# Layer norms on GpSimd in an attention stream: issued in pieces, behind spreads and splits; one MLP job moved

## The chip, the cores and the metric

One core of a Trainium2 chip runs the whole kernel. The metric is the device time of one execution in microseconds (us), shown as the median of several runs. TensorE (PE), VectorE (DVE), ScalarE (ACT), GpSimd (POOL) and SyncE (SP, which issues DMAs) each work through their own list of instructions in order and meet at semaphores.

## The reference

Four transformer layers on x (4, 256, 256) with a context of the same shape. Layer 0 is one attention with a norm behind it, layer 1 is a block of three norms, two attentions and an MLP, and layers 2 and 3 are blocks of 16 heads of 128 each. The change lies in layers 0 and 1:

```
# layer 0                              # layer 1
o = attention(x, ctx, mask0)           h1 = ln1(x)
x = x + o @ Wo + bo                    x = x + self_attention(h1) @ w_ao + b_ao
x = (x - mean) * rsqrt(var + 1e-6)     h2 = ln2(x)
x = x * gamma + beta                   x = x + cross_attention(h2, ctx) @ w_co + b_co
                                       h3 = ln3(x)
                                       x = x + gelu(h3 @ w1 + b1) @ w2 + b2
```

All matrix products but the scores and the values are made of three passes over operands that are split in a high and a low part.

## The kernel before

Layers 0 and 1 are one *stream* of 256 units (a few heads of one batch element b in one attention a). Attention a = 0 is layer 0 with 32 units for each b, a = 1 and 2 are the two attentions of layer 1 with 16 each. A loop over *steps* s stands in each engine's program, and in it each engine does its part of several units: PE makes the scores of units s and s + 1 (`scores`, L698, at even s), the transposes of unit s - 2 (L769) and the products with v of units up to s - 5 (L717); DVE adds the mask and takes the row maximum of unit s (L1138; one step later where it also multiplies by a mask, L1147); ACT takes the exponential of unit s - 3 (L845) and copies transposes out of PSUM (L835), a part of which DVE copies (L1131). A step is a place in each engine's list and no clock: what ties the engines together is the semaphores alone, and with them a ring of four score banks and one of six buffers W.

Work between the units hangs on the tables `due["pe"]`, `due["v"]`, `due["a"]`, `due["p"]` by step; `put` appends to them and `place` finds a free step for a PE job. In an engine's list, jobs of one step follow the order in which they were put. For each half of a batch element's heads, `ob`, there are the reciprocal of the sums on DVE (`recip`), its spreading over columns on POOL (`spread`, writes `rspread`, L961), the transposes of that on PE (`rx`, L781), a product on DVE (`of`), and a split in high and low part on ACT and POOL (`oh`, `ol`, L967). The output product `o` on PE (L676) needs both halves.

Behind each `o` comes a norm. DVE adds x (L1070) and takes means and variances (`moments`, L1074 to L1078). POOL makes 1/sqrt in `root`: two instructions and three Newton turns of four, each 128x2, and each waiting for the one ahead of it (L916 to L929). For a = 0 the norm of layer 0 itself follows on X (L985 to L993, one subtract and multiply per row tile, then gamma, then beta), DVE takes statistics again (`moments2`), and POOL makes a second `root` and `normalise`s into `xn` (L940, two row tiles), adds a bias to X (`bias_x`, L901) and sometimes prepares a mask. For a = 1 and 2 there is one norm. PE then transposes `xn` (job `h`, L636), DVE, ACT and POOL write it as `h_hi` and `h_lo` (L1039, L816, L897), and jobs `q`, `k` and `v` use it, whose splits on POOL are L897 too.

All of a norm on POOL stood in one step, NORM_AT, and the second one five steps later; h stood 12 steps behind o for a = 0 and 7 for the others:

```
st = place(("h", a + 1, b), so + (12 if a == 0 else 7))
put("p", s, "norm", a, b)
put("v", s + 5, "moments2", a, b)
put("p", s + 5, "norm2", a, b)
```

At the end of the stream stands layer 1's MLP, in two halves of 512 rows: eight jobs `w1` (`up`, L737) with a gelu on ACT (L880) and a split on DVE each (L1177, L1179), then two jobs `w2` (`down`, L752), which wait for all eight splits. The last norm's h, of b = 3, stands between the halves. Layers 2 and 3 begin at 576 us with code of their own, which the change leaves alone.

Of the kernel before, what the change touches and what calls it, by code (L numbers as in the profile page):

```python
# [71 lines left out]
def program(nc, io):  # L72
# [338 lines left out]
    MLP_W2 = {0: [270, 271], 1: [287, 288]}  # L411
# [75 lines left out]
    NORMS = sorted((s, w[0], w[1], w[2]) for s, ws in due["p"].items() for w in ws if w[0] in ("norm", "norm2"))  # L487
# [6 lines left out]
    for s in range(STEPS):  # L494
        for w in due["p"].get(s, ()):
# [3 lines left out]
            elif w[0] == "norm2" or w[0] == "norm" and w[1] > 0:  # L499
# [6 lines left out]
    with nc.Block() as block:  # L506

        @block.sync
        def _(sp):
# [23 lines left out]
            def stacks(n):  # L533
# [3 lines left out]
                for kind in "kq":  # L537
# [78 lines left out]
        def _(t):  # L616
            def misc(j):
# [6 lines left out]
                if kind in "cxh":  # L624
# [4 lines left out]
                    else:  # L629
                        t.wait_ge(xn_pool, LN_I[a, b] + 1)  # L630
# [110 lines left out]
            def down(h, r2):  # L741
                t.wait_ge(mw_lo, 4)
                t.wait_ge(g_ready, (h + 1) * FT)
                t.wait_ge(ring_free, mlp_order.index(("w2", h, r2)) - 3)
                ps = mlp_bank(("w2", h, r2))
                for r in range(2):
# [3 lines left out]
                    for f in range(FT):  # L750
                        for lhs, rhs in hi_passes(gs_hi[:, f, c], gs_lo[:, f, c], mw2h[:, f, :], mw2l[:, f, :]):
# [132 lines left out]
        def _(p):  # L884
# [26 lines left out]
            def root(which, a, b, eps):  # L911
# [3 lines left out]
                p.wait_ge(mom_ready, NORM_I[which, a, b] + 1)  # L915
                nc.gpsimd.tensor_scalar(vareps[:, r], moments[:, r, 1], eps, None, ALU.add).then_inc(p_step, 1)  # L916
                p.wait_ge(p_step, k + 1)
                nc.gpsimd.tensor_scalar(rstd[:, r].bitcast(I32), vareps[:, r].bitcast(I32), -0.5, float(RSQRT_SEED),
                                        ALU.mult, ALU.add).then_inc(p_step, 1)
                k += 2  # L920
                for _ in range(NEWTON):
                    p.wait_ge(p_step, k)
                    nc.gpsimd.tensor_tensor(newt[:, r], rstd[:, r], rstd[:, r], ALU.mult).then_inc(p_step, 1)
                    p.wait_ge(p_step, k + 1)
                    nc.gpsimd.tensor_tensor(newt[:, r], newt[:, r], vareps[:, r], ALU.mult).then_inc(p_step, 1)
                    p.wait_ge(p_step, k + 2)
                    nc.gpsimd.tensor_scalar(newt[:, r], newt[:, r], -0.5, 1.5, ALU.mult, ALU.add).then_inc(p_step, 1)
                    p.wait_ge(p_step, k + 3)
                    nc.gpsimd.tensor_tensor(rstd[:, r], rstd[:, r], newt[:, r], ALU.mult).then_inc(p_step, 1)  # L929
                    k += 4  # L930
                p.wait_ge(p_step, k)

            def normalise(a, b):

                li = LN_I[a + 1, b]
                if li >= 2:
                    p.wait_ge(misc_full, MI[H_ORDER[li - 2]] + 1)
                for r in range(2):
                    rt = 2 * b + r
                    x = nc.gpsimd.tensor_scalar(xn[:, li % 2, r, :], X[:, rt, :], moments[:, rt, 0:1], rstd[:, rt:rt + 1],  # L940
                                                ALU.subtract, ALU.mult)
                x.then_inc(xn_pool, 1)
# [10 lines left out]
            for s in range(STEPS):  # L953
                for w in due["p"].get(s, ()):
# [24 lines left out]
                    elif w[0] == "norm":  # L979
                        _, a, b = w  # L980
                        root("norm", a, b, 1e-6 if a == 0 else 1e-5)
                        if a == 0:
                            for r in range(2):
                                rt = 2 * b + r
                                x = nc.gpsimd.tensor_scalar(X[:, rt, :], X[:, rt, :], moments[:, rt, 0:1], rstd[:, rt:rt + 1],  # L985
                                                            ALU.subtract, ALU.mult)
                            xr = X[:, 2 * b:2 * b + 2, :]
                            x.then_inc(post_step, 1)
                            p.wait_ge(post_step, 2 * b + 1)
                            nc.gpsimd.tensor_tensor(xr, xr, gb_rows[:, 0:1, :].to_broadcast([P, 2, D]),  # L990
                                                    ALU.mult).then_inc(post_step, 1)
                            p.wait_ge(post_step, 2 * b + 2)
                            nc.gpsimd.tensor_tensor(xr, xr, gb_rows[:, 1:2, :].to_broadcast([P, 2, D]),  # L993
                                                    ALU.add).then_inc(x_ready, 1)
                        else:
                            normalise(a, b)
                            p.wait_ge(xn_pool, LN_I[a + 1, b] + 1)
                            bias_x(a + 1, b)
                            if a == 1 and b == 0:
                                mask_prep(2, 0)  # L1000
                    elif w[0] == "norm2":
                        _, a, b = w
# [1120 lines left out]
```

## Time and profile before

| | us |
|---|---|
| median of 3 runs | 2074.53 (2074.42 to 2077.73) |
| the profiled execution's own time | 2075.54 |
| its span in the profile | 2073.6 |
| stream with its MLP | 0 to 576 of the span |
| TensorE busy, whole span | 1862.0 (90%) |
| mean granted clock | 0.957 of full speed |

Times in the views are microseconds from the start of the span. The view by stretch gives each engine's busy time in a stretch that one chooses, the clock that TensorE was granted there (1.00 is 2.4 GHz, half of it 1.2 GHz) and what DMA did. The view of waits sums the idle time ahead of an instruction by what ended it. A wait shown for "issue" is one for which the profile has no single releaser. In the timeline, several equal instructions in a row are one line with their count.

### The profile page before, as it was taken

Reading aid. Unit: us, or ns where it says so; the run is one execution under the profiler, and the core shown is the slowest. Engines: PE = TensorE matmul, PEld = TensorE weight load, DVE = VectorE, ACT = ScalarE, POOL = GpSimd, SP = SyncE. Lnnn points to the kernel's source line nnn. Section 1 sums busy time; section 2 is a strip of 40 time slices with the busy share of each in tenths; the row PEclk is TensorE's granted clock in tenths of the full one; section 3 lists DMA queues with packets and bytes.
Section 4 is the critical chain, followed back from the end, with each engine's and each line's share of the span. In section 5 each row is a group of like instructions: output and inputs, shape, how many; then the busy total and the mean of one; then the engine's idle time right before and its main releaser. Section 6 shows DMA issues by size and latency. Waiting matters only on the chain.

```text
span 2073.6 us, 42402 instructions
## 1 busy us (share of the span) xinstructions
PE 1862.0 (90%) x13166; PEld 1595.3 (77%) x13166; DVE 1393.3 (67%) x3687; ACT 1250.6 (60%) x3399; POOL 745.6 (36%) x1062
## 2 busy tenths in 40 slices
PE   6887777877879999989999997899999989999978
PEld 5655455655769998878999985789899878988967
DVE  5876688987456666666666666566666666666664
ACT  5866687988246656646666553266666556666631
POOL 4423445345134333333333332143333333333330
PEclk8988898998999999999999998999999999999989
DMA  6212032350011000100010001000100001001000
GB/s 180 57 47 61 16 79 49 85 149 1 1 59 42 21 20 29 32 21 21 21 41 20 20 26 44 17 22 21 41 20 20 27 23 35 21 20 40 6 1 21
DMA packets 65300, 76.70 MB, mean 37 GB/s; under 512 B 6777, under 2 KB 52089, under 8 KB 65146
## 3 DMA queue, kind: packets, MB, share of 16 engines
q1 hardware_dynamic: 64458, 74.09, 12.5%
q8 instruction: 76, 1.25, 0.2%
q14 instruction: 78, 0.64, 0.1%
q10 hardware_dynamic: 688, 0.73, 0.1%
HBM read 48.58 MB, written 1.05 MB: 24 GB/s over the span
## 4 chain that ended last, share of the span: by engine, by line
PE 59%; DVE 5%; ACT 4%; issue 3%; DVEq 0%; POOL 0%; ACTq 0%
PE PS L1596 17%; PE PS L1612 9%; PE PS L1625 9%; PE PS L1534 8%; PE PS L1509 7%; PE PS L1523 4%; PE PS L1230 2%; PE PS L1582 1%; DVE vr_lo L1907 1%; ACT hf L1247 1%; ACT vr_hi L1705 1%; DVE gb_lo L1271 1%; DVE nmaxb L1939 1%; PE PS L1630 1%; DVE pT_lo L1918 0%
## 5 line engine op out<-in xcount | busy, mean ns | idle before, releaser
L1727 ACT ACTIVATE shared<-PS,nmaxb 128x257 f32<-128x257 f32 x512 | 238.8, 473 | 78.4 <-DVE nmaxb L1939 78.1
L845 ACT ACTIVATE W<-W,nmax 128x256 f32<-128x256 f32 x512 | 254.9, 503 | 26.2 <-DVE nmax L1138 25.9
L1819 POOL TENSOR_TENSOR shared<-shared,rsb 128x512 f32<-128x512 f32 x256 | 267.0, 1043 | 0.0
L1817 POOL TENSOR_TENSOR p_key<-shared,rsb 128x2 f32 (+1 forms) x256 | 49.7, 194 | 556.0 <-DVE rsb L1944 556.0
L1713 ACT ACTIVATE pT_hi<-PS 128x512 fp32r<-128x512 f32 x256 | 153.3, 599 | 159.3 <-PE PS L1523 158.1
L769 PE MATMUL PS<-ident,W 128*128 128x128 f32 x1024 | 179.8, 305 | 69.7 <-ACT W L845 31.3
L769 PEld LDWEIGHTS PS<-ident,W 128*128 128x128 f32 x1024 | 122.0, 153 | 117.7 <-issue 51.4
L1918 DVE TENSOR_TENSOR pT_lo<-PS,pT_hi 128x512 fp32r<-128x512 f32 x256 | 175.0, 684 | 23.0 <-ACT pT_hi L1713 23.0
L1939 DVE TENSOR_REDUCE nmaxb<-PS 128x2 f32<-128x514 f32 x256 | 175.6, 686 | 6.8 <-PE PS L1509 6.7
L1612 PE MATMUL PS<-pT_hi,vr_hi 128*128 128x256 f32 x512 | 156.3, 305 | 12.7 <-DVE vr_lo L1907 9.7
L1625 PE MATMUL PS<-wo_h,oT_hi 128*128 128x256 f32 x512 | 154.1, 301 | 13.2 <-DVE hf L1887 13.2
L1534 PE MATMUL PS<-wv_h,ctx_hi 128*128 128x256 f32 x512 | 147.9, 289 | 11.4 <-DVE vr_lo L1907 7.5
L1523 PE MATMUL PS<-ident,shared 128*128 128x128 f32 x1024 | 153.9, 273 | 3.8 <-POOL shared L1819 1.9
L1509 PE MATMUL PS<-kT_hi,qT_hi 128*128 128x258 f32 x512 | 149.3, 292 | 6.8 <-DVE qT_lo L1902 6.5
L1902 DVE SCALAR_TENSOR_TENSOR qT_lo<-PS,bc,qT_hi 128x512 fp32r<-128x512 f32 x128 | 96.2, 751 | 82.0 <-ACT qT_hi L1701 82.0
L1705 ACT ACTIVATE vr_hi<-PS 128x512 fp32r<-128x512 f32 x128 | 76.4, 597 | 117.8 <-PE PS L1534 117.8
L1509 PE MATMUL PS<-kT_lo,qT_hi 128*128 128x258 f32 x512 | 144.9, 283 | 0.0
L1534 PE MATMUL PS<-wv_h,ctx_lo 128*128 128x256 f32 x512 | 144.6, 282 | 0.0
L1625 PE MATMUL PS<-wo_l,oT_hi 128*128 128x256 f32 x512 | 144.5, 282 | 0.0
L1625 PE MATMUL PS<-wo_h,oT_lo 128*128 128x256 f32 x512 | 144.4, 282 | 0.0
L1612 PE MATMUL PS<-pT_lo,vr_hi 128*128 128x256 f32 x512 | 144.3, 282 | 0.0
L1612 PE MATMUL PS<-pT_hi,vr_lo 128*128 128x256 f32 x512 | 144.3, 282 | 0.0
(259 smaller groups left out, 5930.0 us busy)
## 6 DMA issues: line engine op xcount, KB each, us to landing
k_st<-k_hl SPq DMA_DIRECT2D x96, 128.0 KB, 2.7
q_st<-q_hl SPq DMA_DIRECT2D x96, 128.0 KB, 2.6
stage_k<-in_wk SPq DMA_DIRECT2D x32, 256.0 KB, 3.5
stage_v<-in_wv SPq DMA_DIRECT2D x32, 256.0 KB, 4.4
stage_q<-in_wq SPq DMA_DIRECT2D x32, 256.0 KB, 4.1
stage_o<-in_wo SPq DMA_DIRECT2D x32, 256.0 KB, 2.7
mst<-in_w SPq DMA_DIRECT2D x4, 1024.0 KB, 6.4
mws<-in_s_w SPq DMA_DIRECT2D x2, 1024.0 KB, 6.2
```

Of the source, the lines that this page charges most:

```text
L769: mm = nc.tensor.transpose(turn_bank(w)[:, tt * S + qt * P:tt * S + (qt + 1) * P], W[:, i % 6, qt * S + tt * P:qt * S + (tt + 1) * P], ide ...
L845: e = nc.scalar.activation(W[:, i % 6, qt * S:(qt + 1) * S], W[:, i % 6, qt * S:(qt + 1) * S], ACT.Exp, bias=nmax[:, i % 4, qt:qt + 1], sc ...
L1509: mm = nc.tensor.matmul(PS[:, 2 * (s % 2) + qt, 0:KC], lhs, rhs, start=(i == 0), stop=(i == 2))
L1523: mm = nc.tensor.transpose(PS[:, 4, tt * S + qt * P:tt * S + (qt + 1) * P], pb[:, s % 4, qt, tt * P:(tt + 1) * P], ident[:])
L1534: mm = nc.tensor.matmul(ps[:, r * S:(r + 1) * S], lhs, rhs, start=(i == 0), stop=(i == 5))
L1596: mm = nc.tensor.matmul(ps, lhs, rhs, start=(i == 0), stop=(i == 5))
L1612: mm = nc.tensor.matmul(ps[:, r * S:(r + 1) * S], lhs, rhs, start=(i == 0), stop=(i == 5))
L1625: mm = nc.tensor.matmul(ps[:, r * D:(r + 1) * D], lhs, rhs, start=(i == 0), stop=(i == 5 and not with_key))
L1727: e = nc.scalar.activation(pb[:, sl, qt, 0:S + 1], PS[:, 2 * (s % 2) + qt, 0:S + 1], ACT.Exp, bias=nmaxb[:, sl, qt:qt + 1], accum_out=sumb ...
L1819: nc.gpsimd.tensor_tensor(pb[:, sl, :, 0:S], pb[:, sl, :, 0:S], rsb[:, sl, :].unsqueeze(2).to_broadcast([P, 2, S]), ALU.mult).then_inc(nor ...
L1918: nc.vector.tensor_tensor(pT[1][:, s % 4, :], PS[:, 4, :], pT[0][:, s % 4, :].bitcast(F32), ALU.subtract).then_inc(pt_lo, 1)
L1939: nc.vector.tensor_reduce(nmaxb[:, sl, :], PS[:, 2 * (s % 2):2 * (s % 2) + 2, 0:S + 1], AX.X, ALU.max, negate=True).then_inc(max_done, 1)
```

## The change

The norms on POOL become pieces of one step each: three pieces for the Newton turns (the first with the two instructions ahead of them), then, for layer 0's own norm, one piece for each row tile, one for gamma and one for beta (seven in all), and for the others one for each row tile and one for the bias (six). Within a step, POOL's jobs are sorted: spreads, then `ol`, splits and weight splits, then the pieces, then the MLP's weight splits. `moments2` and `norm2` stand 8 instead of 5 steps behind the first norm, and `h` 16 instead of 12 steps (a = 0) or 8 instead of 7 steps behind `o`. The PE jobs q, k, v and o around them find other steps by `place`. `xn` has a semaphore count per row tile. SP copies q's stacks ahead of k's where q is split first. In the MLP's first half the second `w2` moves from step 271 to 275, behind `h` of b = 3, and `down` waits for each of the eight splits just ahead of its first use. No computation is added or left out.

```diff
-            st = place(("h", a + 1, b), so + (12 if a == 0 else 7))
+            st = place(("h", a + 1, b), so + (16 if a == 0 else 8))
...
-        put("p", s, "norm", a, b)
+        for i in range(7 if a == 0 else 6):
+            put("p", s + i, "norm", a, b, i)
         if a == 0:
-            put("v", s + 5, "moments2", a, b)
-            put("p", s + 5, "norm2", a, b)
+            put("v", s + 8, "moments2", a, b)
+            for i in range(6):
+                put("p", s + 8 + i, "norm2", a, b, i)
...
-    MLP_W2 = {0: [270, 271], 1: [287, 288]}
+    MLP_W2 = {0: [270, 275], 1: [287, 288]}
...
+    for ws in due["p"].values():
+        ws.sort(key=lambda w: ("spread", "ol", "split", "wsplit", "norm", "norm2", "mwsplit").index(w[0]))
...
-                for kind in "kq":
+                for kind in "kq" if SI["k", a, b] < SI["q", a, b] else "qk":
...
-                        t.wait_ge(xn_pool, LN_I[a, b] + 1)
+                        t.wait_ge(xn_pool, 2 * LN_I[a, b] + 2)
...
-                t.wait_ge(g_ready, (h + 1) * FT)
...
                     for f in range(FT):
+                        if r2 == 0 and r == 0:
+                            t.wait_ge(g_ready, h * FT + f + 1)
...
-            def normalise(a, b):
+            def normalise(which, a, b, r):
...
+                p.wait_ge(p_step, (NORM_I[which, a, b] + 1) * NORM_STEPS)
...
+                        which, a, b, i = w
+                        if i < 3:
+                            root(which, a, b, i)
+                        elif which == "norm" and a == 0:
+                            post_norm(b, i)
+                        elif i < 5:
+                            normalise(which, a, b, i - 3)
                         else:
+                            p.wait_ge(xn_pool, 2 * LN_I[a + 1, b] + 2)
                             bias_x(a + 1, b)
```

GpSimd before, where the second norm of b = 0 ends: two rows of the last Newton turn, `xn`, the bias, then the spread of ob 2 (`rspread`), which was due at step 50, two steps behind the norm's step, and `ol` of the same ob.

```order
L927 TENSOR_SCALAR newt<-newt 128x2
L929 TENSOR_TENSOR rstd<-rstd,newt 128x2
L940 TENSOR_SCALAR xn<-X,moments,rstd 128x256 x2
L901 TENSOR_TENSOR X<-X,bo_rows 128x512
L961 COPY rspread<-rsum 128x256
L967 TENSOR_TENSOR o_lo<-of_sb,o_hi 128x256
L897 TENSOR_TENSOR h_lo<-hf,h_hi 128x2x256
```

And now (the changed kernel has line numbers of its own: spread L981, `ol` L987, `xn` L961): the end of the first norm of b = 0 with the spread behind it, and then the end of the second norm.

```order
L945 TENSOR_SCALAR X<-X,moments,rstd 128x256 x2
L949 TENSOR_TENSOR X<-X,gb_rows 128x512
L952 TENSOR_TENSOR X<-X,gb_rows 128x512
L981 COPY rspread<-rsum 128x256
L924 TENSOR_SCALAR vareps<-moments 128x2
L927 TENSOR_SCALAR rstd<-vareps 128x2
```

```order
L935 TENSOR_SCALAR newt<-newt 128x2
L937 TENSOR_TENSOR rstd<-rstd,newt 128x2
L961 TENSOR_SCALAR xn<-X,moments,rstd 128x256
L987 TENSOR_TENSOR o_lo<-of_sb,o_hi 128x256
L961 TENSOR_SCALAR xn<-X,moments,rstd 128x256
L908 TENSOR_TENSOR X<-X,bo_rows 128x512
L904 TENSOR_TENSOR h_lo<-hf,h_hi 128x2x256
```

The spread has moved from behind the whole second norm to ahead of it, and `ol` from behind the norm to between the two row tiles of `xn`.

TensorE before, between the halves of the MLP: the last rows of the second `w2`, the transposes of the last norm's `xn`, and the first of the second half's `w1`.

```order
L752 MATMUL PS<-mw2h,gs_hi 128x256
L752 MATMUL PS<-mw2l,gs_hi 128x256
L752 MATMUL PS<-mw2h,gs_lo 128x256
L636 MATMUL PS<-ident,xn 128x128 x4
L737 MATMUL PS<-h_hi,mw1h 128x512
L737 MATMUL PS<-h_lo,mw1h 128x512
```

And now, where L759 is `w2` and L642 the transposes:

```order
L759 MATMUL PS<-mw2h,gs_hi 128x256
L759 MATMUL PS<-mw2l,gs_hi 128x256
L759 MATMUL PS<-mw2h,gs_lo 128x256
L642 MATMUL PS<-ident,xn 128x128 x4
L759 MATMUL PS<-mw2h,gs_hi 128x256
L759 MATMUL PS<-mw2l,gs_hi 128x256
```

The transposes stand between the first and the second `w2`, so 48 matmuls stand between them and the second half's first `w1`.

## Rows read from the trace of the kernel before

**Rows 1.** Busy time by stretch: start:end, us, engines' busy us (instructions), granted clock, DMA share, GB/s.
```profile
73.21:96.78 23.57, 20.33 (x187) 13.81 (x186) 19.87 (x94) 21.52 (x77) 6.00 (x16) 1.00 0.40 101
96.78:133.03 36.25, 27.15 (x194) 17.67 (x193) 21.70 (x97) 22.15 (x76) 18.04 (x30) 0.76 0.01 3
133.03:157.44 24.41, 20.46 (x187) 13.86 (x187) 20.57 (x95) 20.06 (x74) 3.44 (x14) 1.00 0.37 96
157.44:193.95 36.51, 27.30 (x191) 18.09 (x190) 21.99 (x97) 22.15 (x76) 16.79 (x29) 0.77 0.02 5
193.95:219.38 25.43, 21.98 (x189) 14.60 (x188) 19.87 (x92) 19.95 (x74) 3.45 (x14) 0.93 0.44 120
219.38:256.26 36.88, 24.79 (x191) 16.69 (x190) 21.98 (x97) 22.04 (x76) 18.78 (x30) 0.81 0.02 5
...
283.73:355.03 71.30, 53.56 (x423) 37.97 (x422) 56.13 (x233) 55.91 (x180) 37.73 (x71) 0.85 0.22 57
355.03:444.38 89.35, 75.72 (x661) 55.07 (x660) 83.48 (x346) 81.62 (x266) 40.54 (x62) 0.96 0.32 81
444.38:513.20 68.82, 50.07 (x393) 33.58 (x393) 55.54 (x234) 59.20 (x186) 38.27 (x68) 0.86 0.27 78
513.20:576.00 62.80, 54.45 (x324) 47.69 (x322) 26.32 (x58) 14.71 (x23) 11.82 (x21) 0.91 0.00 1
```

**Rows 2.** The same view, score matmuls (L698) alone, in two of these stretches.
```profile
73.20:96.77 23.57, 4.01 (x32) 2.37 (x32) 1.00 0.40 101
96.77:133.02 36.25, 4.89 (x32) 2.98 (x32) 0.76 0.01 2
```

**Rows 3.** Waits between 25 and 520 us: waiter <- releaser: total us, times, longest.
```profile
POOL o_lo L967 <- ACT o_hi L862: 65.6, 18, 7.1
...
PE PS L781 <- POOL rspread L961: 22.1, 7, 6.1
...
DVE stats L1074 <- issue: 11.4, 4, 3.3
...
POOL q_hl L897 <- ACT q_hl L816: 28.6, 8, 7.6
```

**Rows 4.** Timeline, 92 to 113 us: start, us, engine, line, [idle before <-releaser].
```profile
93.57 0.23 POOL L916 TENSOR_SCALAR vareps<-moments 128x2 f32<-128x2 f32 x1 [2.37 <-DVE moments L1078]
...
101.40 1.26 POOL L993 TENSOR_TENSOR X<-X,gb_rows 128x512 f32<-128x512 f32 x1
...
102.70 0.42 DVE L1074 BATCH_NORM_STATS2 stats<-X 128x6 f32<-128x256 f32 x1 [3.30 <-issue]
...
103.97 0.23 POOL L916 TENSOR_SCALAR vareps<-moments 128x2 f32<-128x2 f32 x1
...
105.65 0.35 DVE L1155 RECIPROCAL rsum<-sums 128x32 f32<-128x32 f32 x1
...
107.92 2.44 POOL L940 TENSOR_SCALAR xn<-X,moments,rstd 128x256 f32<-128x256 f32 x2
...
111.65 0.40 POOL L961 COPY rspread<-rsum 128x256 f32<-128x256 f32 x1
...
112.19 0.66 PE L781 MATMUL PS<-ident,rspread 128*128 128x128 f32 x2 [2.34 <-POOL rspread L961]
```

**Rows 5.** Timeline of the MLP at the stream's end, GpSimd (POOL).
```profile
526.38 0.30 POOL L916 TENSOR_SCALAR vareps<-moments 128x2 f32<-128x2 f32 x1 [6.63 <-DVE moments L1078]
...
532.02 2.44 POOL L940 TENSOR_SCALAR xn<-X,moments,rstd 128x256 f32<-128x256 f32 x2
```

**Rows 6.** Timeline of the same MLP, TensorE (PE).
```profile
529.74 0.36 PE L752 MATMUL PS<-mw2h,gs_hi 128*128 128x256 f32 x1 [2.01 <-issue]
...
542.82 0.60 PE L636 MATMUL PS<-ident,xn 128*128 128x128 f32 x4
...
546.52 0.50 PE L737 MATMUL PS<-h_hi,mw1h 128*128 128x512 f32 x1 [3.10 <-POOL h_lo L897]
...
561.54 0.49 PE L752 MATMUL PS<-mw2h,gs_hi 128*128 128x256 f32 x1 [2.01 <-issue]
```

More of the change, by code:

```diff
@@ L486, in program @@
     LN_I = {j[1:]: i for i, j in enumerate(H_ORDER)}
-    NORMS = sorted((s, w[0], w[1], w[2]) for s, ws in due["p"].items() for w in ws if w[0] in ("norm", "norm2"))
+    for ws in due["p"].values():
+        ws.sort(key=lambda w: ("spread", "ol", "split", "wsplit", "norm", "norm2", "mwsplit").index(w[0]))
+    PIECES = [w for s in sorted(due["p"]) for w in due["p"][s] if w[0] in ("norm", "norm2")]
+    NORMS = [(s, w[0], w[1], w[2]) for s in sorted(due["p"]) for w in due["p"][s] if w[0] in ("norm", "norm2") and w[3] == 0]
+    assert PIECES == [w + (i,) for _, *w in NORMS for w in [tuple(w)] for i in range(7 if w == ("norm", 0, w[2]) else 6)]
     NORM_I = {(w, a, b): i for i, (s, w, a, b) in enumerate(NORMS)}
@@ L498, in program @@
                     XB_I[0, b] = len(XB_I)
-            elif w[0] == "norm2" or w[0] == "norm" and w[1] > 0:
+            elif (w[0] == "norm2" or w[0] == "norm" and w[1] > 0) and w[3] == 5:
                 XB_I[w[1] + 1, w[2]] = len(XB_I)
@@ L909, in mask_prep, with root @@
                                         ALU.mult).then_inc(ma_ready, 1)
-            def root(which, a, b, eps):
+            def root(which, a, b, i):
                 r = slice(2 * b, 2 * b + 2)
                 k = NORM_I[which, a, b] * NORM_STEPS
-                p.wait_ge(mom_ready, NORM_I[which, a, b] + 1)
-                nc.gpsimd.tensor_scalar(vareps[:, r], moments[:, r, 1], eps, None, ALU.add).then_inc(p_step, 1)
-                p.wait_ge(p_step, k + 1)
[L918 to L931, printed above, removed]
@@ L933, in normalise @@
-            def normalise(a, b):
+                if i == 0:
+                    p.wait_ge(mom_ready, NORM_I[which, a, b] + 1)
+                    nc.gpsimd.tensor_scalar(vareps[:, r], moments[:, r, 1], 1e-6 if (which, a) == ("norm", 0) else 1e-5, None,
+                                            ALU.add).then_inc(p_step, 1)
+                    p.wait_ge(p_step, k + 1)
+                    nc.gpsimd.tensor_scalar(rstd[:, r].bitcast(I32), vareps[:, r].bitcast(I32), -0.5, float(RSQRT_SEED),
+                                            ALU.mult, ALU.add).then_inc(p_step, 1)
@@ new lines, in root, with post_norm @@
+                nc.gpsimd.tensor_tensor(rstd[:, r], rstd[:, r], newt[:, r], ALU.mult).then_inc(p_step, 1)
+            def post_norm(b, i):
+                xr = X[:, 2 * b:2 * b + 2, :]
+                if i < 5:
+                    rt = 2 * b + i - 3
+                    p.wait_ge(p_step, (NORM_I["norm", 0, b] + 1) * NORM_STEPS)
+                    nc.gpsimd.tensor_scalar(X[:, rt, :], X[:, rt, :], moments[:, rt, 0:1], rstd[:, rt:rt + 1], ALU.subtract,
+                                            ALU.mult).then_inc(post_step, 1)
+                elif i == 5:
+                    p.wait_ge(post_step, 3 * b + 2)
+                    nc.gpsimd.tensor_tensor(xr, xr, gb_rows[:, 0:1, :].to_broadcast([P, 2, D]), ALU.mult).then_inc(post_step, 1)
+                else:
+                    p.wait_ge(post_step, 3 * b + 3)
+                    nc.gpsimd.tensor_tensor(xr, xr, gb_rows[:, 1:2, :].to_broadcast([P, 2, D]), ALU.add).then_inc(x_ready, 1)
@@ L935, in normalise @@
+            def normalise(which, a, b, r):
                 li = LN_I[a + 1, b]
-                if li >= 2:
+                rt = 2 * b + r
+                p.wait_ge(p_step, (NORM_I[which, a, b] + 1) * NORM_STEPS)
+                if li >= 2 and r == 0:
                     p.wait_ge(misc_full, MI[H_ORDER[li - 2]] + 1)
[L938 to L941, printed above, removed]
```

41 lines of the change are left out of this document (13 added, 28 removed).

## The prediction

> **What bounds the kernel now.** The chain of waits on the page starts at 576 us and holds nothing of the stream, so I read the view by stretch first, on stretches of 16 steps that I cut at the starts of score matmuls. Two of them with the scores alone show that both hold 32 score matmuls, which is 16 steps, though one takes 23.57 us and the other 36.25 [rows 2]. That pattern repeats three times in layer 0: 23.57, 24.41 and 25.43 us without a norm, 36.25, 36.51 and 36.88 with one [rows 1]. The busy time of DVE and ACT is nearly the same in both kinds (19.9 to 22.2 us): the long ones hold no more work, they hold waits, and TensorE's granted clock falls in them from 0.93 to 1.00 to 0.76 to 0.81. In layer 1 the norms of the first 32 steps give 71.30 us, where the clean 48 steps behind them take 89.35, so 59.6 for 32.
>
> The timeline of one such place, b = 0, says what is late [rows 4]. POOL starts the first norm at 93.57 and ends it at 102.66. DVE, whose second statistics stand only five steps behind, sits idle for 3.30 us until then. POOL then splits a weight and starts the second root at 103.97. The reciprocal for the next spread starts at 105.65 and takes 0.35, so the spread could run at 106.0, but the whole second norm stands ahead of it in POOL's list, and it runs at 111.65. PE waits for it (2.34 us, and longer at other places), and everything behind stops: the four-bank and six-buffer rings let no engine run on. The list of waits has the same: 22.1 us of PE for the spread in seven waits, 11.4 of DVE ahead of statistics in four [rows 3].
>
> At the end of the stream the MLP has three waits of PE: 2.01 us ahead of each half's first `w2` and 3.10 us ahead of the second half's `w1` [rows 6].
>
> **The change, part by part.** The pieces add no instruction on POOL and take none away. A step is no clock, so a piece runs as soon as the one ahead of it is through; what changes is who stands between.
>
> *Spread ahead of the second norm, statistics three steps later.* In the example the spread now stands directly behind the first norm. Its input would be there soon after DVE passes step 50, so it can run at about 103 instead of 111.65. DVE was free at 99.40 (102.70 less 3.30); three more steps at 23.57 / 16 = 1.47 us bring it to 103.8, past the first norm's end at 102.66. So neither wait should be left. What then sets the pace is ACT, with PE and DVE close behind, as in the short stretches. There the busiest engine is 21.5, 20.6 and 22.0 us busy in 23.57, 24.41 and 25.43, 87%; the long ones hold 22.1 of ACT, so I take 22.1 / 0.87 = 25.4 us each: 109.64 - 76.2 = 33.4 us to be had. From above it is 109.64 - 73.41 = 36.2, if they become like the short ones; from below, nothing.
>
> *What is late next: `xn`.* Now `ol` stands between the two row tiles of `xn`, and it waits for ACT's `oh`. In the example: statistics take 1.3 (102.70 to 103.97) and end at 105.1, the root takes 3.95 us (103.97 to 107.92), the first tile half of 2.44, so 110.3. The product `of` stands on DVE three steps behind the statistics, at 105.1 + 4.4 = 109.5, `oh` follows by 110 or so, then `ol` and the second tile: about 112 [rows 4]. PE begins step 48 at 96.78, where the stretch begins, and is at step 57 at 96.78 + 9 x 1.47 = 110. So I put 2 us of new wait at each h. DVE has by then the scores of two more units, which covers it in part, so this is rather the dear side; the cheap side is zero. Three of them in layer 0 leave 33.4 - 6 = 27.4.
>
> *Layer 1's stream.* Excess of the first 32 steps: 71.30 - 59.6 = 11.7. Last stretch, with the MLP's weight splits: 68.82 against ACT's 59.20 plus two thirds of the clean stretch's slack over DVE (89.35 - 83.48 = 5.9, so 3.9): 5.7. Together 17.4; four norms there, less 2 us each: 9.4. The clean 48 steps stay as they are, ACT and DVE are over 90% busy in them. Where `place` moves q, k, v and o, and where the weight splits go ahead of a norm, I cost nothing: their users stand 16 or more steps on, and if that cover were gone a weight split would cost its 1.3 us (102.66 to 103.97) each. SP's copies keep their number and go out with q first; no wait for them is in the list behind the stream's start, so nothing either.
>
> *The MLP.* Waiting for each split just ahead of its first use takes away 2.01 us twice: only the eighth split is late, and 21 matmuls go ahead of it. The second `w2` behind h covers 3.10. But h itself needs `xn`, which lands at 532.02 + 2.44 = 534.46 [rows 5]; PE would begin `w2` at 527.73, and 96 of its matmuls took 13.08 (529.74 to 542.82), so 48 take up to 6.5 and end by 534.3 or somewhat sooner: a wait of 0.2 to 1 [rows 6]. I take 7.1 - 0.7 = 6.4. The granted clock is 0.91 here, so 18% of 62.8 us, 11.3, ran at 1.2 GHz; at 2.4 that work gives back at most 5.6, and I take half, since one wait stays: 2.6. Sum 9.0, bounds 6.1 (a wait of 1, nothing from the clock) and 12.7 (no wait, all of it).
>
> Why `xn` is that late: this root took 5.64 us (526.38 to 532.02) and not 3.95. The Trainium skill, page "SBUF — State Buffer", section "SBUF: two separate sides", says that GpSimd and VectorE hold a shared port pair by an exclusive lock, the one blocking the other; VectorE splits gelu's output at that time, so the trace agrees as far as the 5.64 goes. By the Trainium skill's page the wait at h stays, and the MLP gives 9.0; were the root to take 3.95 there, h would not wait and it would be 9.7.
>
> **The sum.** 27.4 + 9.4 + 9.0 = 45.8 us less than the profiled execution's 2075.54, of which the span is 2073.6 and 1.9 lies around it and stays: 2029.7. The median of the runs is 1.0 below that execution, so I say **2029** for it. All ceilings together are 36.2 + 17.4 + 12.7 = 66, 2009.
>
> **The rivals.** *The wait moves from the spread to `xn` in good part.* Each of the 12 norms costs 2 us more than I put, 24 in all: 2029 + 24 = 2053. For it: `ol` stands inside nine of the twelve norms, and two of them have splits of q or k there too; POOL's waits for those are 3.6 us in the mean (65.6 / 18 for `o_hi`, 28.6 / 8 for q) [rows 3]. Against: DVE's two units of cover.
>
> *The queue turns against the norms, slower than before.* POOL's list is in order, so at nine norms `xn` and the bias stand behind a wait for ACT, which waits for DVE, which waits for PE, which stands still at h. Price at the longest wait for `o_hi`, 7.1 us: 64, and 7.6 twice for q's splits: 79 [rows 3]. Without my 2 us the gain is 33.4 + 17.4 + 9 = 60, so 2075.5 - 60 + 79 = 2095. It decides from a mean of 60 / 9 = 6.7 us on; a mean of 6.2 to 7.1 leaves the time within 0.2%, 4 us, which is about what a measurement of this kernel tells from no change. Against it: the mean is 3.6 now, and mostly while nobody waits for POOL.
> The Trainium skill, page "TensorE: Matmul & The Clock Gate", section "Architectural detail: the array is 16× 32×32, not 1× 128×128", calls GpSimd's queue a strict first-in-first-out. The trace agrees, since the spread stood from 106.0 to 111.65 behind work that it didn't need. By that rule a piece can never pass an `ol` that isn't ready, which is what this rival lives on.
>
> *The order of pieces does nothing.* If spread and statistics only hide another bound of the long stretches, the MLP alone gives 9: 2066. Against it: the same engines with the same busy time take 24 us next door.
>
> **How the numbers follow.** Forecast 0.60, wait moved to `xn` 0.22, MLP alone 0.06, queue against the norms 0.12, half of it within 0.2% and half slower. Faster: 0.60 + 0.22 + 0.06 = 0.88; same 0.06; slower 0.06. The range takes in the ceilings and the first rival, 2009 to 2053, and leaves out 0.18.
>
> **What would show it.** Right: 16 steps with a norm in layer 0 take 24 to 28 us at a granted clock over 0.9; no wait of PE for the spread above 1 us and none of DVE ahead of statistics; a wait of PE for `xn` of some 2 us at h; the MLP some 9 us shorter, with no wait ahead of `w2`. Wrong: PE waits for `xn` of 4 us and more, or stretches that stay above 30 us though the spread is on time, which would mean that another engine's order set them.

## The result and the profile after

The changed kernel takes **2018.82 us** (median of 4 runs, 2016.76 to 2019.83) where the kernel before, on the same chip, takes 2074.48 (2072.62 to 2077.73): a ratio of 0.9729, 95% interval 0.9712 to 0.9746. The gain is 55.7 us by the medians and 58.8 between the two profiled executions (2075.54 and 2016.76; their spans are 2073.6 and 2014.8). Forecast were 2029, a gain of 45.8 between executions, and a range of 2009 to 2053.

The view by stretch of the changed kernel, cut like before at the starts of score matmuls (steps 48, 64, 80 and so on), answers to [rows 1]. Its columns are the same:

```profile
core 0: us, PE busy (x) PEld busy (x) DVE busy (x) ACT busy (x) POOL busy (x), PEclk, DMA share, GB/s
...
96.47:122.80 26.33, 21.38 (x192) 14.28 (x192) 21.97 (x99) 22.23 (x80) 15.31 (x29) 1.00 0.07 17
122.80:147.31 24.51, 20.65 (x190) 13.96 (x189) 20.09 (x90) 19.28 (x70) 5.09 (x16) 1.00 0.32 81
147.31:173.38 26.07, 21.39 (x191) 14.28 (x190) 21.97 (x99) 22.23 (x80) 15.15 (x28) 1.00 0.09 21
...
197.90:223.98 26.08, 21.39 (x191) 14.28 (x190) 22.35 (x100) 22.23 (x80) 17.07 (x29) 1.00 0.09 21
223.98:250.77 26.79, 21.16 (x190) 14.14 (x189) 24.97 (x103) 23.80 (x78) 7.07 (x20) 0.99 0.35 88
250.77:315.06 64.29, 54.86 (x436) 39.50 (x435) 56.73 (x237) 56.69 (x183) 36.11 (x58) 0.87 0.27 69
315.06:400.97 85.91, 73.57 (x650) 53.12 (x650) 81.38 (x339) 79.27 (x256) 42.13 (x75) 0.98 0.30 78
400.97:456.32 55.35, 43.35 (x350) 28.66 (x349) 49.22 (x212) 52.64 (x165) 31.87 (x53) 0.88 0.34 101
456.32:518.07 61.75, 56.22 (x367) 48.45 (x366) 33.31 (x86) 22.75 (x49) 18.84 (x37) 0.94 0.00 1
```

The three stretches of layer 0 that hold a norm took 36.25, 36.51 and 36.88 us and now take 26.33, 26.07 and 26.08. ScalarE's and VectorE's busy time is what it was; the waits are gone, and the granted clock is 1.00, so 2.4 GHz, where it was 0.76 to 0.81. The timeline of the same place as in [rows 4], b = 0, shows the new order:

```profile
101.32 0.35 DVE L1160 RECIPROCAL rsum<-sums 128x32 f32<-128x32 f32 x1
101.33 1.27 POOL L952 TENSOR_TENSOR X<-X,gb_rows 128x512 f32<-128x512 f32 x1
102.54 0.40 POOL L981 COPY rspread<-rsum 128x256 f32<-128x256 f32 x1
102.65 0.42 DVE L1079 BATCH_NORM_STATS2 stats<-X 128x6 f32<-128x256 f32 x1 [0.28 <-issue]
...
103.77 0.23 POOL L924 TENSOR_SCALAR vareps<-moments 128x2 f32<-128x2 f32 x1 [0.83 <-DVE moments L1083]
...
104.38 0.44 PE L788 MATMUL PS<-ident,rspread 128*128 128x128 f32 x2 [0.57 <-DVE pt L1136]
...
107.71 1.23 POOL L961 TENSOR_SCALAR xn<-X,moments,rstd 128x256 f32<-128x256 f32 x1
108.91 0.74 POOL L987 TENSOR_TENSOR o_lo<-of_sb,o_hi 128x256 fp32r<-128x256 f32 x1
109.63 1.23 POOL L961 TENSOR_SCALAR xn<-X,moments,rstd 128x256 f32<-128x256 f32 x1
...
111.00 0.63 PE L642 MATMUL PS<-ident,xn 128*128 128x128 f32 x4 [0.78 <-POOL xn L961]
```

The spread runs at 102.54 and no longer at 111.65, directly behind the first norm's last piece (L952). VectorE waits 0.28 us ahead of the second statistics and no longer 3.30. `o_lo` stands between the two tiles of `xn`, as forecast, and finds `o_hi` ready. The h transposes (L642) wait 0.78 us. The list of waits in 25 to 520 us answers to [rows 3] (columns: us in total, times, longest):

```profile
POOL o_lo L987 <- ACT o_hi L869: 55.1, 17, 7.1
...
PE PS L776 <- DVE of_sb L1112: 14.4, 14, 2.0
...
PE PS L642 <- POOL xn L961: 3.5, 4, 1.1
```

TensorE has no wait for the spread left (it was 22.1 us in seven), VectorE none ahead of statistics but that 0.28 (11.4 in four). GpSimd still waits 7.1 us at worst for `o_hi`; what TensorE waits for GpSimd is the 3.5 us for `xn` alone.

The MLP, from the last score matmul to the load that opens layer 2, took 73.32 us before:

```profile
503.27:576.59 73.32, 61.37 (x367) 52.60 (x366) 33.30 (x86) 22.43 (x49) 18.28 (x37) 0.88 0.00 1
```

It now takes 61.75 (the last row of the first fence), with the same 367 matmuls. What stands ahead of the first `w1` took 9.97 us before and takes 9.75 now. From the first `w1` on, the view has these rows for the kernel before, the changed kernel and run 1, which is the kernel before with the MLP's edit alone:

```profile
513.24:576.59 63.35, 54.41 (x324) 47.65 (x322) 26.61 (x58) 14.67 (x23) 11.78 (x22) 0.91 0.00 1
466.07:518.07 52.00, 49.06 (x325) 43.48 (x323) 27.38 (x60) 14.87 (x22) 12.05 (x21) 1.00 0.00 1
512.51:564.52 52.01, 49.09 (x325) 43.47 (x323) 26.71 (x58) 14.46 (x22) 11.73 (x22) 1.00 0.00 1
```

Of these 11.35 us, TensorE's busy time gave 54.41 - 49.06 = 5.35 and its idle time 8.94 - 2.94 = 6.00. The timeline answers to [rows 6]: no wait ahead of the first `w2` (L759), 1.12 us at h(3,3), the transposes of the last norm's `xn`, and none ahead of the second half's first layer (L743):

```profile
480.11 0.29 PE L759 MATMUL PS<-mw2h,gs_hi 128*128 128x256 f32 x1
...
487.15 0.63 PE L642 MATMUL PS<-ident,xn 128*128 128x128 f32 x4 [1.12 <-POOL xn L961]
...
493.38 0.40 PE L743 MATMUL PS<-h_hi,mw1h 128*128 128x512 f32 x1
```

Where the 58.8 us between the two spans came from, stretch by stretch:

| stretch | forecast | measured |
|---|---|---|
| layer 0, three stretches with a norm | 27.4 | 109.64 - 78.48 = 31.2 |
| layer 0, all the rest | 0 | 1.1 |
| layer 1 in the stream, steps 128 to 254 (256.26 to 503.27; now 223.98 to 456.32) | 9.4 | 247.0 - 232.3 = 14.7 |
| MLP, from the last score matmul | 9.0 | 11.6 |
| behind 576 us | 0 | 0.3 |

### The profile page after: what moved, and what is told of

The parts are those of the page before. It is cut to its first block, busy times and chain, and to the rows that moved or that the text cites. A ratio compares the mean times of both kernels' runs of the same rounds, so it can differ in the third digit from the quotient of the medians.

```text
span 2014.8 us, 42402 instructions
## 1 busy us (share of the span) xinstructions
PE 1838.3 (91%) x13166; PEld 1579.3 (78%) x13166; DVE 1390.9 (69%) x3687; ACT 1247.6 (62%) x3399; POOL 746.0 (37%) x1062
## 4 chain that ended last, share of the span: by engine, by line
PE 61%; DVE 5%; ACT 4%; issue 4%; DVEq 0%; POOL 0%; ACTq 0%
PE PS L1601 17%; PE PS L1617 9%; PE PS L1630 9%; PE PS L1539 8%; PE PS L1514 8%; PE PS L1528 5%; PE PS L1235 2%; PE PS L1587 1%; DVE vr_lo L1912 1%; ACT hf L1252 1%; ACT vr_hi L1710 1%; DVE gb_lo L1276 1%; DVE nmaxb L1944 1%; PE PS L1635 1%; ACT qT_hi L1706 0%
## 5 line engine op out<-in xcount | busy, mean ns | idle before, releaser
L776 PE MATMUL PS<-ident,W 128*128 128x128 f32 x1024 | 170.5, 295 | 55.6 <-ACT W L852 24.8
L776 PEld LDWEIGHTS PS<-ident,W 128*128 128x128 f32 x1024 | 115.0, 147 | 104.6 <-issue 37.8
L1539 PE MATMUL PS<-wv_h,ctx_hi 128*128 128x256 f32 x512 | 148.0, 289 | 11.4 <-DVE vr_lo L1912 7.5
L1539 PE MATMUL PS<-wv_l,ctx_hi 128*128 128x256 f32 x512 | 144.4, 282 | 0.0
```

The source lines that it names most:

```text
L776: mm = nc.tensor.transpose(turn_bank(w)[:, tt * S + qt * P:tt * S + (qt + 1) * P], W[:, i % 6, qt * S + tt * P:qt * S + (tt + 1) * P], ide ...
L1539: mm = nc.tensor.matmul(ps[:, r * S:(r + 1) * S], lhs, rhs, start=(i == 0), stop=(i == 5))
```

## The experiments

The theory was the prediction's: a spread that stands in GpSimd's in-order list behind a norm stops TensorE, and the second statistics stop VectorE; the new order and the later steps take both away, and the MLP's gain is separate. The rivals were that the pieces do it by themselves, that the later steps do it and the spread's place is a symptom, and that the MLP's gain is partly the stream's. Each run was timed beside the kernel before on the same chip; the ratios are to that. The kernel before itself took 2074.46 to 2075.93 us by its medians on these chips, so a difference of 1 or 2 us between two runs tells nothing.

| run | median us | ratio, 95% interval |
|---|---|---|
| 1 MLP's edit alone | 2064.93 | 0.9957 (0.9940 to 0.9974) |
| 2 all but the MLP's edit | 2029.38 | 0.9785 (0.9769 to 0.9801) |
| 3 whole norms, later steps | 2019.86 | 0.9734 (0.9718 to 0.9751) |
| 4 pieces, old steps | 2038.95 | 0.9828 (0.9811 to 0.9844) |
| 5 spread behind the second norm | 2057.79 | 0.9908 (0.9891 to 0.9924) |
| 6 pieces, only the statistics early | 2037.31 | 0.9814 (0.9798 to 0.9830) |
| 7 MLP: tile by tile alone | 2022.85 | 0.9750 (0.9734 to 0.9766) |
| 8 MLP: move alone | 2022.58 | 0.9743 (0.9727 to 0.9759) |
| 9 `oc`, `of`, `oh` a step earlier | 2026.91 | 0.9769 (0.9744 to 0.9794) |
| 10 h at 18 and 9 | 2014.89 | 0.9714 (0.9688 to 0.9739) |
| 11 both of these | 2025.13 | 0.9754 (0.9731 to 0.9778) |
| 12 h at 18 and 8 | 2013.68 | 0.9705 (0.9689 to 0.9720) |

### 1 and 2: the MLP and the stream apart

Run 1 is the kernel before with `MLP_W2 = {0: [270, 275], ...}` and the wait of each tile; run 2 is the changed kernel with these two undone:

```diff
-    MLP_W2 = {0: [270, 275], 1: [287, 288]}
+    MLP_W2 = {0: [270, 271], 1: [287, 288]}
...
+                t.wait_ge(g_ready, (h + 1) * FT)
...
-                        if r2 == 0 and r == 0:
-                            t.wait_ge(g_ready, h * FT + f + 1)
```

> The kernel before with the MLP's edit alone. Theory (the gains of stream and MLP are separate, each from its own waits): the stretch from the last score matmul to the big layers' weight load shrinks from 73.3 us to about 62, as in the changed kernel, and the stream stays: 2074.5 - 11.6 = 2063. Rival A (part of the MLP's gain came from the stream, whose last norms are through earlier): 2066 to 2070, with a wait of TensorE for xn at h(3,3) of 3 us or more.

> The changed kernel with the MLP's edit undone. Theory: 2018.8 + 11.6 = 2030, with the waits of 2 us ahead of each half's first w2 and of 3 us ahead of the second half's w1 back. Rival A: 2022 to 2027.

The MLP's edit gives 10.3 us alone (2075.18 to 2064.93) and 10.6 on top of the rest (2029.38 to 2018.82). By its time alone run 1 stands between theory and rival A (the interval is 3.5 us to either side). Its profile decides: from the first `w1` on its MLP takes 52.01 us and the changed kernel's 52.00, and the wait at h(3,3) is 1.1 us in both, so neither depends on the stream. The two parts add up, and rival A falls.

### 3 and 4: pieces without later steps, later steps without pieces

Run 3 issues each norm whole, in its first step:

```diff
-            put("p", s + i, "norm", a, b, i)
+            put("p", s, "norm", a, b, i)
...
-                put("p", s + 8 + i, "norm2", a, b, i)
+                put("p", s + 8, "norm2", a, b, i)
```

Run 4 keeps the pieces and the sorting, with the steps of before (the last three pieces of a first norm share a step, since the second norm now begins five steps on):

```diff
-            st = place(("h", a + 1, b), so + (16 if a == 0 else 8))
+            st = place(("h", a + 1, b), so + (12 if a == 0 else 7))
...
-            put("p", s + i, "norm", a, b, i)
+            put("p", s + (min(i, 4) if a == 0 else i), "norm", a, b, i)
...
-            put("v", s + 8, "moments2", a, b)
+            put("v", s + 5, "moments2", a, b)
...
-                put("p", s + 8 + i, "norm2", a, b, i)
+                put("p", s + 5 + i, "norm2", a, b, i)
```

> The changed kernel with its later steps, but each norm issued whole in its first step. Theory (what counts is that the spread stands ahead of the second norm, and the statistics three steps later bring that about by themselves): layer 0's stretches stay at 26 to 27 us, the norms of layers 1 and 2 lose 1 us or less each where a spread or o_lo falls inside one: 2022, between 2019 and 2027. Rival B (the pieces do it, since a whole norm of some 9 us keeps GpSimd from everything else): layer 0's three stretches go back to 32 us or more and the time to 2040 or more.

> The changed kernel with its pieces and their order, but the steps of before: second statistics five steps behind the first, h 12 and 7 steps behind the output product. Theory: no wait of TensorE for the spread above 1 us, but VectorE's wait ahead of the second statistics is back (3.3 us in the example) and xn is needed four steps, 6 us, sooner, so TensorE waits 2 to 3 us at h: some 5 us in each of layer 0's three stretches, 31 us each, about 2036, between 2028 and 2045. Rival C (the order of the pieces does all of it, the later steps nothing): 2019 to 2023. Rival D (the later steps do all of it): 2055 or more.

Run 3 is as fast as the changed kernel, 1.0 us apart with intervals that cover each other: the pieces as such are worth nothing that can be measured. Rival B falls. Run 3 keeps the sorting of GpSimd's jobs within a step; no run takes that apart from the later steps, nor SP's copies with q first. With the second norm due eight steps behind the first, the spread (due seven behind) stands ahead of it even when it is issued whole. In layer 1, where a spread still falls inside a whole norm, TensorE waits again, but seldom. The first stretch with a norm and the list of waits of run 3:

```profile
97.37:122.96 25.59, 21.38 (x192) 14.28 (x191) 21.97 (x99) 22.23 (x80) 15.26 (x29) 1.00 0.09 21
...
PE PS L788 <- POOL rspread L981: 6.9, 3, 4.7
```

Run 4 lies 20.1 us above the changed kernel, where 17 were expected. Its stretches of layer 0 take 32.10, 31.95 and 31.38 us. Its list of waits has no wait for the spread. The first of these stretches, and two of its waits:

```profile
97.17:129.27 32.10, 24.03 (x193) 16.01 (x192) 21.68 (x97) 21.88 (x76) 16.87 (x30) 0.89 0.01 3
...
DVE stats L1079 <- issue: 13.3, 4, 3.5
...
PE PS L642 <- POOL xn L961: 5.1, 5, 2.2
```

The five waits for `xn` all stand behind 315 us: the 2 to 3 us that were expected at each h of layer 0 did not come. The timeline of run 4 shows what VectorE's wait does to the others:

```profile
101.99 1.26 POOL L952 TENSOR_TENSOR X<-X,gb_rows 128x512 f32<-128x512 f32 x1
103.29 0.42 DVE L1079 BATCH_NORM_STATS2 stats<-X 128x6 f32<-128x256 f32 x1 [3.51 <-issue]
...
105.07 0.51 ACT L852 ACTIVATE W<-W,nmax 128x256 f32<-128x256 f32 x1 [3.31 <-DVE nmax L1143]
...
105.70 1.11 PE L776 MATMUL PS<-ident,W 128*128 128x128 f32 x4 [4.57 <-DVE pt L1136]
```

VectorE stands 3.51 us in front of an `X` that GpSimd has not finished; ScalarE's exponentials, which need VectorE's maxima, stand 3.31, and TensorE 4.57. So neither C nor D holds: of the 46 us between run 1 and the changed kernel, pieces in order with the old steps give 26.0, and the later steps the other 20.1. Later steps without pieces (run 3) give all of it, because they also move the second norm behind the spread.

### 5: the spread put back behind the second norm

GpSimd's list alone is changed; every other engine has the order of the changed kernel. The second norm is whole here, and `ol` stands behind it too; so it is in run 3 (`o_lo` at 112.34 us, behind the bias), which costs nothing, so what is left to blame is the spread's place:

```diff
-                put("p", s + 8 + i, "norm2", a, b, i)
+                put("p", s + 7, "norm2", a, b, i)
...
-        ws.sort(key=lambda w: ("spread", "ol", "split", "wsplit", "norm", "norm2", "mwsplit").index(w[0]))
+        ws.sort(key=lambda w: ("norm2", "spread", "ol", "split", "wsplit", "norm", "mwsplit").index(w[0]))
```

> The changed kernel, with one thing put back on GpSimd's queue: the four spreads that fall beside a second norm stand behind that whole norm again. PE, VectorE and ScalarE have the very order of the changed kernel. Theory (TensorE stands still for the late spread): the spread of b = 0 runs at about 112 us and not at 102.5, TensorE waits 5 us or more for it at each of four places, and each costs about 7 us: 2047, between 2037 and 2055. Rival E (the later steps alone give the gain; where the spread stands is a symptom): 2019 to 2024.

Run 5 is 39.0 us slower than the changed kernel: the mechanism holds and rival E falls, but the cost is above the 28 that were expected, and the time just above the range that was given. The timeline of run 5 at b = 0:

```profile
102.31 0.35 DVE L1160 RECIPROCAL rsum<-sums 128x32 f32<-128x32 f32 x1
...
111.23 1.26 POOL L908 TENSOR_TENSOR X<-X,bo_rows 128x512 f32<-128x512 f32 x1
112.43 0.40 POOL L981 COPY rspread<-rsum 128x256 f32<-128x256 f32 x1
...
112.98 0.66 PE L788 MATMUL PS<-ident,rspread 128*128 128x128 f32 x2 [8.18 <-POOL rspread L981]
```

The reciprocal was ready at 102.66; the copy of 0.40 us ran at 112.43, behind a norm that it doesn't need. The list of waits and the view by stretch of run 5:

```profile
PE PS L788 <- POOL rspread L981: 34.2, 4, 10.0
```

```profile
97.45:133.97 36.52, 25.35 (x191) 16.99 (x190) 22.23 (x99) 22.40 (x80) 15.36 (x29) 0.81 0.06 15
...
159.92:196.96 37.04, 26.12 (x192) 17.84 (x192) 22.24 (x99) 22.40 (x80) 15.55 (x28) 0.78 0.09 22
```

With four places of 8 to 10 us the long stretches of before are back, clock and all: 36.52, 37.04, and 38.45 behind them, against 36.25, 36.51 and 36.88 in [rows 1]. The fourth place lies in steps 144 to 176, which take 69.18 us and 64.29 in the changed kernel. The expectation took 7 us for each; the waits are 34.2 / 4 = 8.6, and in the three stretches of layer 0 the lower clock comes on top.

Runs 4 and 5 together say how the two waits of before stood to each other. With both, a stretch takes 36 us (before); with the statistics' wait alone 32 (run 4); with the spread's alone 37 (run 5); with neither 26. So to take away the spread's wait by itself gave less than half, and to take away VectorE's by itself nothing. The reason is not that one wait is longer than the other. In the kernel before, TensorE's transposes of the spread in these three stretches began 15.4, 15.3 and 17.4 us behind the stretch's start, and in run 5 15.5, 15.3 and 17.4: GpSimd's chain of first norm, second norm and spread sets that time in both. Before, part of it passed as VectorE's 3.30 us, which made TensorE come later and wait 2.34 at b = 0 [rows 4]; without VectorE's wait TensorE comes sooner and waits 8.18. The wait moved, and no time was won.

### 6: which of the later steps

As run 4, with h at 16 and 8 again:

```diff
-            st = place(("h", a + 1, b), so + (12 if a == 0 else 7))
+            st = place(("h", a + 1, b), so + (16 if a == 0 else 8))
```

> As the pieces with the old steps, which took 2038.95 us, but with h 16 and 8 steps behind the output product, so only the second statistics stand early. Theory (VectorE's idle time ahead of the second statistics, 13.3 us in four there, is what the old steps cost; h costs little): some 4 to 6 us less, 2034, between 2030 and 2038. Rival F (it was h that came too early): 2019 to 2025.

Only 1.6 us less than run 4, under the 4 to 6 expected but in the range: VectorE's 13.4 us ahead of four statistics stay, and the time with them. Rival F falls. The three steps of the statistics and of the norm behind them are worth 2037.31 - 2018.82 = 18.5 us, h's four steps next to nothing as long as the statistics are early; what they are worth with the late ones no run shows.

### 7 and 8: the two edits of the MLP apart

Run 7 undoes the move of `w2` alone, run 8 the waits tile by tile alone (the lines are those of run 2).

> The changed kernel with the MLP's second w2 of half 0 back at step 271, tile by tile waits kept. Theory: the waits of 2 us ahead of each half's first w2 stay away, the one of about 3 us ahead of the second half's w1 comes back, some of it at the low clock: 2018.8 + 4.5 = 2023, between 2021 and 2026.

> The changed kernel with w2 moved but waiting for all eight tiles at once. Theory: two waits of 2 us are back and with them some of the low clock, the wait ahead of the second half's w1 stays away: 2018.8 + 6 = 2025, between 2022 and 2028. If tiles and move do not add up to the 11 us that both took, one of them works only with the other.

They lie 4.0 and 3.8 us above the changed kernel, inside both ranges. In run 7's list of waits TensorE waits 4.0 us for `h_lo` ahead of L743, in run 8's 2.0 us twice ahead of L758, the `w2` matmul. Each edit does its own wait. By the medians 4.0 and 3.8 make 7.8 of the 10.3 to 10.6 that both give, and the intervals are 3 us and more to either side. The profiles tell more: from the first `w1` on, the MLP takes 52.00 us in the changed kernel, 56.46 in run 7, 58.17 in run 8 and 62.32 in run 2, which has neither edit. So 4.5 and 6.2 stand against 10.3 for both: within what single profiles can tell, the two add up.

### 9 to 12: is there more to be had

What the list of waits of the changed kernel has left of this chain is TensorE's wait for `of` (14.4 us in 14) and for `xn` (3.5 in four). Run 9:

```diff
-                              ("pe", 5, "rx"), ("a", 6, "oc"), ("v", 7, "of"),
-                              ("a", 8, "oh"), ("p", 8, "ol")
+                              ("pe", 5, "rx"), ("a", 5, "oc"), ("v", 6, "of"),
+                              ("a", 7, "oh"), ("p", 8, "ol")
```

Runs 10, 11 and 12 set h's offsets, `so + (18 if a == 0 else 9)` in 10 and, with run 9's edit, in 11, and `so + (18 if a == 0 else 8)` in 12.

> The changed kernel with three small steps one step earlier: ScalarE's copy oc (behind the last values product), VectorE's product of and ScalarE's oh. The spread's matmul holds one of the two turn banks until of has read it, and of is what TensorE's transposes now wait for 14 times, 14.4 us, and what the list of waits of the changed kernel has left of this chain. Theory (that wait is on the path): the bank comes free some 1.4 us sooner each time and half of the 14.4 us goes: 2012, between 2007 and 2016. Rival G (ScalarE's and VectorE's own work sets the pace there, so TensorE's wait is slack): 2017 to 2021. Rival H (ScalarE now waits for the values product ahead of oc, and its exponentials queue behind it): 2020 to 2026.

> The changed kernel with h 18 and 9 steps behind the output product. Theory (the waits of TensorE for xn that are left are on the path): 3.5 us in four waits less at most, 2016, between 2014 and 2019. Rival (h is no longer what anyone waits for, and q, k and v come out closer to their users): 2019 to 2023.

> Both of these together. Theory: the sum of what each gives alone, 2009 by the two theories, 2019 by the rivals.

> h 18 steps behind the output product in layer 0, as in the run before, but 8 in layers 1 and 2, as in the changed kernel. With 18 and 9, the score matmuls of steps 48 to 144 took 150.6 us (153.3 in the changed kernel) and of 144 to 176 59.6 (64.3), but of 176 to 240 119.0 (114.7). Theory (each offset acts on its own layer): the first two gains stay and the loss of 4.3 goes: 2011, between 2008 and 2014. Rival (the stretches trade with one another, and what one gives the next takes): 2015 to 2020.

Run 9 is 8.1 us slower, as rival H had it; the two intervals just touch, but all four of its executions lie above all four of the changed kernel, and run 11 lies 10.2 us above run 10, which lacks this edit alone. TensorE's wait for `of` is gone from its list of waits, and this stands there in its place:

```profile
ACT of_sb L862 <- PE PS L723: 16.3, 21, 1.7
```

ScalarE now stands ahead of its copy until the values product is through, with the exponentials queued behind it. A wait of TensorE was exchanged for one of an engine with more work: from step 48 to 224 of the changed kernel (304.5 us) ScalarE is busy for 265.0 us and TensorE for 254.8.

Run 10 took 2014.89 us, in the theory's range, and TensorE has no wait for `xn` left in the attentions; that it beats the changed kernel is not shown, since the intervals overlap. Run 11 gave neither sum that was expected; it gave that of the two measured effects: + 8.1 - 3.9 on 2018.8 is 2023, and it took 2025.13. Run 12 took 2013.68 (2011.15 to 2015.79), all five runs below all four of the changed kernel, though the two ratios' intervals still touch (0.9705, 0.9689 to 0.9720, against 0.9729, 0.9712 to 0.9746). It beats the kernel before clearly; that it beats the changed one, by some 5 us, is likely and not shown. Its view by stretch, from step 48 on:

```profile
96.65:119.53 22.88, 19.41 (x180) 12.82 (x180) 21.18 (x97) 21.61 (x79) 14.43 (x28) 1.00 0.09 20
119.53:147.96 28.43, 24.09 (x203) 16.45 (x202) 20.94 (x92) 20.25 (x70) 6.01 (x16) 0.94 0.27 70
...
308.75:424.08 115.33, 95.92 (x841) 68.39 (x840) 108.26 (x456) 105.68 (x342) 57.34 (x113) 0.97 0.39 106
424.08:452.47 28.39, 23.20 (x170) 15.07 (x170) 22.83 (x97) 26.23 (x80) 16.95 (x16) 0.76 0.00 1
```

The stretch with the norm takes 22.88 us, less than the quiet ones, and its neighbour 28.43: with h, q and k two steps later, the twelve matmuls of k went over the border (180 and 203 matmuls, where the changed kernel has 192 and 190). The sum of the two is 51.3, against 50.8. So a stretch's time is not to be read without its neighbour's. Steps 48 to 144 together took 152.1 us, where run 10 has 150.6 and the changed kernel 154.3 (the expectation's 153.3 is not what its rows give, 250.77 - 96.47). Steps 176 to 240 came down to 115.3 from run 10's 119.0, as its theory had it, but 1.9 us of that came back in the stretch behind. The time lies inside the theory's range, but it is 1.2 us from run 10, which can't be told from nothing: whether each offset acts on its own layer stays open.

## Why the prediction was right, point by point

The time fell inside the range, 10 us below the point. By the prediction's own steps:

**The long stretches hold waits and no work: right.** It took 22.1 us of ScalarE over 87% for 25.4 us a stretch. With the measured 0.78 us at h that is 26.2; measured were 26.33, 26.07 and 26.08. The clock is over 0.9 in all of them, as asked for.

**Spread at about 103, no wait left for spread or statistics: right**, 102.54 and 0.28 us. Run 5 shows the spread's place as a cause, run 4 VectorE's wait. What the step left unsaid is that the later steps do both at once; the pieces were not needed for it (run 3).

**`xn` at 2 us for each norm in the stream: the term that was mis-sized.** It took 14 us off the sum, for seven norms. Measured were 0.78 us at each of three in layer 0 and none at the eight h between them and the first `w1` (the prediction counted four norms there); the fourth wait of the list is the MLP's. In the example the second statistics began at 102.65 and not 103.8, because VectorE came to them 1.4 us sooner than at the pace of a quiet stretch; from there on all took what was reckoned, with `o_hi` ready in time. So `xn` was through at 110.86 where 112 was reckoned; TensorE came at 110.2, where 110 was reckoned. Without this term the sum is 45.8 + 14 = 59.8; measured were 58.8. That it comes so near is in part luck, since without `xn` the other terms err both ways: layer 0's three stretches and layer 1 by 2.2 and 2.7 us too much, the MLP by 2.6 too little, and 1.4 came from where nothing was forecast.

**Layer 1 in the stream: 17.4 to be had, 9.4 forecast, 14.7 measured**, the same term again. The split was off: the first 32 steps gave 7.0 and not 11.7 less the waits, and 3.4 came from the "clean 48 steps", which were to stay as they are (89.35 to 85.91). They were not clean: three h stood in them, at 360, 391 and 425 us, one with a wait of 0.71 us for `xn`. They hold 650 matmuls in place of 661 now and 2.1 us less of VectorE's work, so in part this is work that went over the border.

**The MLP: 9.0 forecast, 11.6 in the profile, 10.3 to 10.6 by medians.** The waits gave 6.0 of idle time where 6.4 was forecast, h(3,3) waiting 1.12 us where 0.2 to 1 was said. The second term that was mis-sized is the clock's: it was put at 2.6, half of its bound of 5.6, since one wait stays; TensorE's busy time fell by 5.35, nearly all of the bound, and the granted clock is 1.00 from the first `w1` on, with that wait in it.

That h waits at all comes from GpSimd's slow root, as forecast. The two lists below are from the timeline of the changed kernel, first GpSimd's, then VectorE's of the same 3 us:

```profile
479.32 0.61 POOL L927 TENSOR_SCALAR rstd<-vareps 128x2 int32<-128x2 int32 x1
480.01 0.25 POOL L931 TENSOR_TENSOR newt<-rstd 128x2 f32<-128x2 f32 x1
480.34 0.65 POOL L933 TENSOR_TENSOR newt<-newt,vareps 128x2 f32<-128x2 f32 x1
...
482.32 0.20 POOL L931 TENSOR_TENSOR newt<-rstd 128x2 f32<-128x2 f32 x1
...
479.18 0.69 DVE L1184 TENSOR_TENSOR gs_lo<-W,gs_hi 128x512 fp32r<-128x512 f32 x1
479.79 0.42 DVE L1182 CAST gs_hi<-W 128x512 fp32r<-128x512 f32 x1
480.24 0.69 DVE L1184 TENSOR_TENSOR gs_lo<-W,gs_hi 128x512 fp32r<-128x512 f32 x1
```

The root takes 5.64 us again (478.93 to 484.57), and 3.94 in the example above (103.77 to 107.71). Each operation of 0.61 to 0.65 us ends within 0.1 us of the end of the VectorE operation that runs beside it, and once VectorE is done, at 482.2, the same operations take 0.20. The Trainium skill, page "SBUF — State Buffer", section "SBUF: two separate sides", says that the one who holds the shared port pair keeps it for the whole instruction and the other is blocked; this trace agrees, operation by operation. No run here moved the root away from VectorE's splits, so what it would give (at most the 1.12 us at h) was not tried.

**The rivals.** *The wait moves to `xn`*: 24 us more were asked for; the four waits there are 3.5 in all. *The queue turns against the norms*: GpSimd's waits for `o_hi` were still 55.1 / 17 = 3.2 us in the mean, far from the 6.7 at which it decides, and none held a piece that TensorE waited for. That this list is worked in order shows in run 5, where a copy of 0.40 us stood ready for some 9.8 behind the norm: there it costs, where the copy is what TensorE needs next. The Trainium skill, page "TensorE: Matmul & The Clock Gate", section "Architectural detail: the array is 16× 32×32, not 1× 128×128", calls GpSimd's queue a strict first-in-first-out; the trace of run 5 agrees. *The order does nothing*: run 1 is that kernel, at 2064.93, and the changed one is 46 us below it.

## What to carry to other kernels

When one engine works through a list in order, ask of each short instruction on it who waits for it, and how long the work is that stands in front; here a 0.40 us copy that stood ready behind a norm stopped TensorE for 8 to 10 us at each of four places and cost 39.0 us. Two waits that hang on the same list are not two gains: with one taken away the other can grow by as much, and here taking away either alone gave back less than half of what both gave in that stretch; move the source of both (here the second statistics and their norm, three steps later) and splitting up the long job may not be needed. Before an instruction is moved earlier because someone waits for it, look at the engine that issues it: ScalarE's 0.37 us copy, one step too early (with VectorE's product and ScalarE's split behind it), cost some 8 us.

## What the runs showed of the hardware that was not expected

A wait of TensorE cost more than its length: the granted clock was lower in the stretches that hold one. In the three stretches of run 4 VectorE waits 3.3 to 3.5 us and TensorE behind it 4.3 to 4.6; the stretches are 5.3 to 5.9 us longer than in the changed kernel, and TensorE's busy time for the same work went from 21.4 to 23.3 to 24.0 at a mean clock of 0.89. In run 5 the first three waits of TensorE, 8.2, 7.9 and 10.0 us, made their stretches 10.2, 11.0 and 12.4 us longer, at 0.78 to 0.81. The MLP's one wait of 1.12 us left the clock at 1.00.

Whether the low clock reaches past the stretch with the wait is not shown. The quiet stretch behind took 25.95 us at 0.93 in run 5 and 24.51 at 1.00 in the changed kernel; but in run 3, where the stretch ahead of it ran at 1.00, it took 26.04 at 0.93 too, and in the kernel before, behind a stretch at 0.76, 24.41 at 1.00.
